# Graph network on one core: streaming sums of layers 0 and 2 in 25 rounds of one target tile instead of 13 rounds of two

## The diff under test

A round now has one target tile and 13 steps, each with the windows of two source tiles; the 25th source tile shares its step with the second window of the pair of the tile with itself. There are 25 rounds. Rounds 0 to 3 are run in the nine blocks 9 to 17, six steps a block (five in the last two); from block 18 on a round takes three blocks (4, 4 and 5 steps); rounds 23 and 24 follow behind the last block. The number of steps (325), the windows read (650) and the matrix multiplications of a step stay. The accumulator `agg_02` holds two source tiles' layer-0 sums stacked on its partitions, so its addition covers 375 columns in place of 250, and the last step of a round adds in four pieces. The row sums of the counts are taken in two operations a step in place of one. The window keys are computed into a small buffer and copied to where layer 3 wants them. The counts lie in DRAM by target tile, and layer 1 reads them through a ring of ten tiles in place of one of five rounds and a fixed last one.

```diff
-BATCHES = ((0, 7), (7, 13), (13, 19), (19, 25))
+BATCHES = ((0, 7), (7, NG))
 RING = 5
-HELD = 5
+HELD = 10
+CATCH_UP = (6, 6, 6, 6, 6, 6, 6, 5, 5)
...
-    for i in range(SIX):
-        alone_block(0, i)
-        beside(i)
-    for i in range(SUB):
-        alone_block(1, i)
-        beside(SIX + i)
-    for i in range(SUB):
-        with_steps(1, SUB + i, 0, first_steps[i])
-    with engine.Fori(2, NG - 1) as m:
-        six(m)
-    for i in range(SUB):
-        with_steps(NG - 1, i, NG - 3, last_steps[i])
-    for n in (NG - 2, NG - 1):
-        for q in range(NT):
-            one_step(n, q)
+    for m in range(SUB):
+        for i in range(SUB):
+            for stage in stages:
+                stage(*block(m, i))
+            beside(m * SUB + i)
+    done = 0
+    for k, n in enumerate(CATCH_UP):
+        with_steps(SUB + k // SUB, k % SUB, [(tile_at(x // NG), x % NG) for x in range(done, done + n)])
+        done += n
+    with engine.Fori(3, 12) as mm:
+        three(mm * 2, Tile(mm * 2 - 2, mm - 1, 0))
+        three(mm * 2 + 1, Tile(mm * 2 - 1, mm - 1, 1))
+    three(NT - 1, tile_at(NT - 3))
+    for d in (NT - 2, NT - 1):
+        for s in range(NG):
+            one_step(tile_at(d), s)
     close()
...
-                    if isinstance(n, int) and n == NG - 1:
-                        sp.wait_ge(landed, NB)
-                    else:
-                        sp.wait_ge(landed, n * SIX + SIX + 1)
+                    if isinstance(t.d, int) and t.d == NT - 1:
+                        sp.wait_ge(landed, NB)
+                    else:
+                        sp.wait_ge(landed, t.d * SUB + (SUB + 1))
...
-                    sums = agg_02[:, q, :, :].rearrange("p l c -> p (l c)")
-                    nc.vector.tensor_tensor(sums, sums, out[:, 0:2 * NP], ALU.add).then_inc(flushed, 1)
+                    if s < NG - 1:
+                        sums = agg_02[:, s, :, :].rearrange("p l c -> p (l c)")
+                        nc.vector.tensor_tensor(sums, sums, out[:, 0:3 * NP], ALU.add).then_inc(flushed, 1)
+                        return
...
-                for n in range(HELD, NG - 1):
-                    sp.wait_ge(used, n - HELD + 1)
-                    sp.dma_start(held[n % HELD][:], g["counts_dram"][n, :, :, :, :]).then_inc(g["count_in"][n % HELD], 16)
+                for p in range(HELD, NT):
+                    sp.wait_ge(summed, p - HELD + 1)
+                    sp.dma_start(held[p % HELD][:], g["counts_dram"][p, :, :, :]).then_inc(g["count_in"][p % HELD], 16)
```

More of the change, by code:

```diff
@@ L1 @@
+from collections import namedtuple
 from contextlib import ExitStack
@@ L445, in in_stream @@
 def in_stream(engine, stages, beside, open_batch, step, close):
-    first_steps, last_steps = (range(0, 4), range(4, 8), range(8, 12)), (range(12, 16), range(16, 20), range(20, NT))
-    openings = [q0 for q0, _ in BATCHES]
+    slots = (range(0, 4), range(4, 8), range(8, NG))
+    openings = [s0 for s0, _ in BATCHES]
     def block(m, i):
[L454 to L465, removed]
+        return m * SUB + i, i, m
+    def one_step(t, s):
+        if s in openings:
+            open_batch(t, openings.index(s))
+        step(t, s)
+    def with_steps(m, i, steps):
         stages[0](*block(m, i))
-        for k, q in enumerate(qs):
-            one_step(n, q)
+        for k, (t, s) in enumerate(steps):
+            one_step(t, s)
             if k + 1 < len(stages):
@@ L470, in with_steps, with three @@
                 stages[k + 1](*block(m, i))
-    def six(m):
+    def three(m, t):
         for i in range(SUB):
-            with_steps(m, i, m - 2, last_steps[i])
+            with_steps(m, i, [(t, s) for s in slots[i]])
+    for m in range(SUB):
         for i in range(SUB):
-            with_steps(m, SUB + i, m - 1, first_steps[i])
-    for i in range(SIX):
-        alone_block(0, i)
-        beside(i)
-    for i in range(SUB):
-        alone_block(1, i)
-        beside(SIX + i)
-    for i in range(SUB):
-        with_steps(1, SUB + i, 0, first_steps[i])
@@ L499, in at_least, with before, slot3, slot5 @@
         engine.wait_ge(sem, value)
[L502 to L506, removed]
-        return None
-    return n - 1, NT + q - lag
-def slot3(q):
-    return 2 if q == NT - 1 else q % 2
+def before(t, s, lag):
+    if s >= lag:
+        return t, s - lag
+    if isinstance(t.d, int) and t.d == 0:
+        return None
+    return Tile(t.d - 1, t.half if t.odd else t.half - 1, 1 - t.odd), NG + s - lag
+def slot3(s):
+    return 2 if s == NG - 1 else s % 2
+def slot5(s):
+    return RING - 1 if s == NG - 1 else s % (RING - 1)
+def reused_after(s):
+    return NG if s == NG - 1 else RING if s < RING - 1 else RING - 1
 def scatter_and_sum(nc, g):
@@ L579, in scatter_and_sum @@
             "first_ready", "first_out", "pad_out", "starts_out", "landed", "normed", "h_in"))
[L580 to L581 removed]
+        keyed, made, weighed, built, copied, counted, freed, flushed, flushed_24 = (sem(n) for n in (
+            "keyed0", "made0", "weighed0", "built0", "copied0", "counted0", "freed0", "flushed0", "flushed_24"))
         counts_out = [sem(f"counts_out{i}") for i in range(2)]
@@ L650, in beside, with open_batch @@
                         sp.wait_ge(tab_in, 16)
-                def open_batch(n, f):
-                    q0, q1 = BATCHES[f]
-                    if isinstance(n, int) and n == NG - 1:
+                def open_batch(t, f):
+                    s0, s1 = BATCHES[f]
+                    if isinstance(t.d, int) and t.d == NT - 1:
                         sp.wait_ge(landed, NB)
                     else:
-                        sp.wait_ge(landed, n * SIX + SIX + 1)
+                        sp.wait_ge(landed, t.d * SUB + (SUB + 1))
                     alone(sp, g)
[L659 to L662, removed]
+                    if not (isinstance(t.d, int) and t.d == 0):
+                        sp.wait_ge(freed, t.d * NG - (NG - s1))
+                        alone(sp, g)
+                    sp.reg_load(starts[0:2 * (s1 - s0)], tab_sb[0:1, bass.ds(t.d * NW + 2 * s0, 2 * (s1 - s0))])
+                    for i in range(2 * (s1 - s0)):
                         at_row = sp.snap(starts[i], min_val=0, max_val=N_ROWS - WIN)
-                        sp.dma_start(window[:, f % 2, i // 2, i % 2, :, :].rearrange("p j e -> p (j e)")[:, 0:ROW + ROW0],
+                        sp.dma_start(window[:, f, i // 2, i % 2, :, :].rearrange("p j e -> p (j e)")[:, 0:ROW + ROW0],
                                      g["rows"][bass.ds(at_row, WIN), :].rearrange("(i j) e -> i (j e)", j=2)[:, 0:ROW + ROW0]
@@ L737, in step @@
                     act.wait_ge(made, k + 1)
[L738 to L741, removed]
+                    for e in range(4):
+                        nc.scalar.activation(weighted[0:PW, r, e, :], hot[:, r, OF_DST, 0:NP, e], ACT.Copy,
+                                             scale=window[:, f, i, e // 2, e % 2, EA_W + M_W:EA_W + M_W + 1].bitcast(F32))
@@ L753, in step @@
[L753 to L756, removed]
+                            act.wait_ge(freed, t.d * NG)
+                        nc.scalar.activation(h_now[:], at(h, t.d, D), ACT.Copy).then_inc(h_in, 1)
+                    if before(t, s, 1):
+                        copy_matrix(*before(t, s, 1))
@@ L758, in _ @@
+                    if i == 3 and not (isinstance(t.d, int) and t.d == 0 and f == 0):
+                        store_counts(*((t, 0) if f else (before(t, 0, 1)[0], 1)))
                 in_stream(act, [prepare, empty_turned], beside, nothing, step,
-                          lambda: [copy_matrix(NG - 1, NT - 1), store_counts(NG - 1, 3)])
+                          lambda: [copy_matrix(tile_at(NT - 1), NG - 1), store_counts(tile_at(NT - 1), 1)])
                 for i in range(2):
-                    act.wait_ge(counts_out[i], 16 * 2 * NG)
+                    act.wait_ge(counts_out[i], 16 * NT)
@@ L892, in open_batch @@
                                                        ALU.subtract)
+                        if f == 1:
+                            last = nc.vector.tensor_tensor(now[:, kind, normal:normal + 1, :], numbers[:, normal:normal + 1, :],
+                                                           bases[:, bass.ds(t.d, 1), NT:NW].to_broadcast([PW, 1, 2]), ALU.subtract)
                     last.then_inc(keyed, 1)
-                    dve.wait_ge(keyed, n * len(BATCHES) + (f + 1))
-                def count(n, q):
-                    f = batch_of(q)
-                    dve.wait_ge(copied, n * NT + (q + 1))
-                    if q == BATCHES[f][0]:
-                        at_least(dve, counts_out[f % 2], (n * 2 + f // 2) * 16)
-                    nc.vector.tensor_scalar(counts[:, f % 2, q - BATCHES[f][0], :, 0:NP],
-                                            ps_mat[slot3(q)][:, 1, 0:2 * NP].rearrange("p (w c) -> p w c", w=2), 1.0, 0.0, ALU.mult,
-                                            ALU.add, accum_out=rowsum[:, bass.ds(n * NT + q, 1)]).then_inc(counted, 1)
```

(94 more changed lines are left out.)

164 lines of the change are left out of this document (77 added, 87 removed).

## The computation

```python
edge_index = jnp.stack([src, dst])
h = jnp.maximum(_layernorm(x), 0.0)
x = x + layer0(h)                               # layer 0
#   row, col = src, dst; B = exp(-edge_weight); out[row] += B * h[col]
h = jnp.maximum(_layernorm(x), 0.0)
x = x + relu((segment_sum(h[src], dst) / max(deg, 1)) @ W + b)   # layer 1
h = jnp.maximum(_layernorm(x), 0.0)
#   layer 2: aggr[src] += edge_attr; out = relu([h, aggr] @ W1 + b1) @ W2 + b2
#   layer 3: msg = relu([h[dst], edge_attr] @ W1a + b1a) @ W1b + b1b,
#            agg = mean of msg by src; out = relu([h, agg] @ W2a + b2a) @ W2b + b2b
```

## The kernel as it stood

| what | value |
|---|---|
| median of 3 runs | 2046.64 us (2046.19 to 2046.69) |
| the profiled execution, its own time | 2041.21 us |
| its span in the profile | 2039.6 us |
| mean granted TensorE clock | 0.871 |
| busy share of the span, PE / DVE / ACT / POOL | 81% / 58% / 52% / 54% |

### Profiler output for the unedited kernel

How to read it: one execution, slowest core, us unless ns; L and a number is a source line. 1 busy time by engine, 2 the same in 40 slices (tenths; PEclk the granted TensorE clock), 3 DMA queues, 4 the chain that set the end, 5 groups by cost and what they waited for, 6 DMA issues and landing times. The chain is left out here.

```text
span 2039.6 us, 56464 instructions
## 1 busy us (share of the span) xinstructions
PE 1647.3 (81%) x17817; PEld 1355.2 (66%) x17817; DVE 1185.3 (58%) x3521; ACT 1065.5 (52%) x2684; POOL 1109.3 (54%) x1006
## 2 busy tenths in 40 slices
PE   3774878887878697969786979699888779999996
PEld 0673766676767576757675768587687557777774
DVE  7445545454645454545454546355544678888885
ACT  0111656565756575647565657487411146666662
POOL 0578787878788878887887888810000022222220
PEclk8555898989989898989898989798887679999998
DMA  8226545444444444444444445343571079999993
GB/s 95 53 50 145 139 125 139 133 132 133 131 133 131 133 131 133 131 132 131 133 131 133 133 130 155 94 115 94 198 265 31 16 233 295 302 305 299 305 301 114
DMA packets 318015, 311.61 MB, mean 153 GB/s; under 512 B 114330, under 2 KB 271639, under 8 KB 316006
## 3 DMA queue, kind: packets, MB, share of 16 engines
q1 hardware_dynamic: 220101, 171.97, 30.8%
q0 software_dynamic: 73200, 69.98, 14.0%
q10 hardware_dynamic: 24497, 66.84, 9.2%
HBM read 227.86 MB, written 79.87 MB: 151 GB/s over the span
## 5 line engine op out<-in xcount | busy, mean ns | idle before, releaser
L677 POOL DMA_INDIRECT sorted_rows<-rowbuf,posbuf x825 | 1014.1, 1229 | 320.7 <-issue 309.0
L1007 PE MATMUL ps_mat<-by_src,weighted 128*125 128x125 f32 x2600 | 385.2, 294 | 203.6 <-ACT by_src L741 203.3
L739 ACT ACTIVATE weighted<-one_hots,window 128x125 f32<-128x125 bf16 x1300 | 422.1, 401 | 236.4 <-DVE one_hots L1128 234.0
L1007 PEld LDWEIGHTS ps_mat<-by_src,weighted 128*125 128x125 f32 x2600 | 331.7, 200 | 247.6 <-issue 167.4
L1678 POOL DMA_DIRECT2D window<-sorted_rows x150 | 82.5, 550 | 438.8 <-issue 252.6
L1652 ACT ACTIVATE by_src<-src_hot 128x500 f32<-128x500 bf16 x325 | 216.6, 674 | 141.8 <-PE ps_msg_t L1628 97.7
L901 DVE TENSOR_SCALAR_CACHE_REDUCE counts<-ps_mat 128x250 bf16<-128x250 f32 x325 | 136.0, 418 | 210.6 <-ACT mat L724 207.5
L1128 DVE TENSOR_TENSOR one_hots<-iota,keys_of_windows 128x1000 bf16<-128x1000 f16 x325 | 220.4, 678 | 38.1 <-issue 24.9
L741 ACT ACTIVATE by_src<-one_hots 128x500 f32<-128x500 bf16 x325 | 211.9, 652 | 0.0
L1628 PE MATMUL ps_msg_t<-by_src,msg 128*64 128x125 f32 x2600 | 211.0, 283 | 0.4 <-issue 0.4
L724 ACT ACTIVATE mat<-ps_mat 125x250 f32<-125x250 f32 x325 | 119.8, 369 | 161.4 <-PE ps_mat L1011 158.5
(11 more groups left out here) (266 smaller groups left out, 2055.8 us busy)
## 6 DMA issues: line engine op xcount, KB each, us to landing
window<-sorted_rows SPq DMA_DIRECT2D x650, 99.0 KB, 2.4
window<-sorted_rows SPq DMA_DIRECT2D x500, 97.5 KB, 4.5
key_row<-key_rows ACTq DMA_DIRECT2D x77, 384.0 KB, 5.6
ea<-in_edge_attr_dram SPq DMA_DIRECT2D x75, 308.0 KB
count_ring<-counts SPq DMA_DIRECT2D x12, 1600.0 KB, 9.0
counts<-counts ACTq DMA_DIRECT2D x39, 384.0 KB
window<-sorted_rows POOLq DMA_DIRECT2D x150, 97.5 KB, 4.5
key_row<-key_rows ACTq DMA_DIRECT2D x26, 512.0 KB, 6.0
```

The costliest lines, as they stand in the source:

```text
L677: nc.gpsimd.indirect_dma_start(g["rows"], bass.IndirectOffsetOnAxis(ap=posbuf[j][:, t:t + 1], axis=0), rowbuf[j][:, t, :], None).then_inc( ...
L739: nc.scalar.activation(weighted[:, q % RING, t, :], hot[:, q % RING, OF_DST, 0:NP, t], ACT.Copy, scale=window[:, f % 2, i, t // 2, t % 2, ...
L1007: nc.tensor.matmul(ps_mat[slot3(q)][0:NP, 0, w * NP:(w + 1) * NP], weighted[:, q % RING, 2 * w + j, :], by_src[:, q % RING, 2 * w + j, :], ...
```

## Forecast, written ahead of the run

The prediction took GpSimd's scatter to bound the stream and TensorE the 119 us behind it. It summed 2046.6 - 63 + 8 + 2 + 1 = 1995 us, range 1980 to 2014.

## Measured

New time over old: 0.9761, so faster.

The kernel before took 2046.41 us (median of 4 runs), the changed one 1997.79 us (median of 4 runs, 1992.84 to 2000.77). The ratio is 0.9761, 95% interval 0.9741 to 0.9781: the change takes 48.6 us off.

What follows compares the result with a forecast made beforehand.

Steps and rivals of the forecast that it cites:

- The gain: Behind the last scatter, a TensorE-bound stretch of 119 us: 24 fewer steps at 2.63 us take 63 us off.
- The price of the six-step blocks: In blocks 9 to 17, TensorE needs 19.1 us a block against GpSimd's 16.7; 8 us given back.
- The head start: Three row buffers let TensorE run one to two blocks ahead, hiding more than half of about 18 us.
- The engine named: TensorE in blocks 9 to 17: six steps and a block's own work make 19.1 us against GpSimd's 16.7.
- its added work: On VectorE, longer addition, split count and copied keys add some 0.35 us a step to 53% busy, off the path.
- The strongest case against: Busier VectorE and denser window reads slow every scatter by 5%: 66 us return, about 2061 us; slower given 0.03.
- the openings and the last step's pieces: In the tail behind the stream, batch openings and the last step's four pieces cost about 2 us.
- 1 us more was forecast: Layer 1's ring moves as much data as before; 1 us was added for it.

## Afterwards

### Why the time came out as forecast, and why one term of the sum did not

**The gain: right in mechanism and size.** The forecast was that a stretch of 119 us behind the last scatter, bound by TensorE at 2.63 us a step, loses 24 of its steps, 63 us. Measured from the last scatter's start to the stream's last addition, it went from 118.7 to 56.0 us, 62.7 us less, and the steps in it from 46 to 22. This is the main cause of the outcome: two rounds of 13 steps instead of two of 25 stand behind the stream. With nothing caught up and three rounds (39 steps) behind it, the kernel still took 2002.8 us, so most of the gain comes from the finer rounds themselves. The third round cost only 20.3 us there: its first reads went out at 1294.7 us, 44 us before the last scatter, and only 6 more steps were left behind that scatter. A round of two tiles holds back 25 steps until the later rows are there; a round of one tile holds back 13.

**The price of the six-step blocks: the step that failed.** The forecast had the scatter give back 8 us, because TensorE needs 19.1 us for such a block against 16.7 us, with more than half of the lack hidden by three row buffers. The last scatter came 20.7 us later, 2.6 times as much. Three things were wrong.

- The sum: nine blocks at 2.4 us are 21.6 us, not about 18, and only seven of the nine have six steps, which is 16.8 us.
- The head start hid next to nothing: in 200 to 400 us GpSimd issued 118 scatters in place of 131, and 13 at 1.52 us are 19.8 us.
- The engine named was not the one that ran out first. With a third of TensorE's instructions of a step (8 of 24) left out in those blocks, GpSimd issued 91 scatters in 240 to 390 us, against 87 in the changed kernel and 99 in the one before; the last scatter stayed at 1354.8 us and the time at 1999.3 us. With five steps a block instead of six, and every operation kept, TensorE was busier (94% against 92%), yet 97 scatters were issued, the last one started at 1337.3 us and the time was 1982.3 us.

**What they did wait for.** The window buffer has two halves. A half can be filled again only when its last step's sums are done; then 12 or 14 reads are issued one after another, at 0.54 to 0.62 us each on average (14 in 8.69 us), and some 4 us later they have landed, while the other half's six or seven steps are used up. So a round took 42.0 us in the stretch where rounds catch up. Six steps a block leave it 13/6 x 16.7 = 36.1 us, five leave it 13/5 x 16.7 = 43.4, the later loop 50: only the six-step blocks are too dense, which is what the runs showed. Seven of them hold 42 steps, 3.2 rounds, and 3.2 x 5.9 = 19 us is the lack by this cycle, an estimate close to the 20.7 us measured. Such a wait can cost clock too: after TensorE had been busy for only 1.00 of 4 us, its granted clock was 0.60 over the next 4 us. VectorE waited 17.8 us for window reads in 240 to 390 us and GpSimd 19.5 us for positions. With half of the reads left out there, a round took 38.6 us and the kernel 1987.3 us; with the same reads in four batches of a round instead of two, the last scatter started at 1339.8 us and the kernel took 1978.9 us, 18.9 us less than the change alone. Either way 95 scatters were issued in 240 to 390 us, 8 of the 12 that were missing. The waits for reads are thus the greater part; for the rest TensorE, 96% busy in both runs, is the likely cause but was not tested by itself. Its demand was put a little high: the 2.63 us a step hold idle time of the tail, and by busy time alone six steps and a block's work are 6 x 2.42 + 3.3 = 17.8 us, the same as 6/13 of the 38.6 us round. Against 16.7 us that lacks 1.1 us a block, some 8 us in seven blocks, an estimate. That this equals the forecast's 8 us is luck, as the forecast had it from a larger lack and a head start.

On such waits the Trainium skill, page "DMA: Bandwidth & Descriptors", section "Anatomy of one DMA — SWDGE (gpsimd) path", says that DMA engines do not wait on semaphores: a wait is served by the sequencer that issues, before it dispatches. The trace agrees: it is the issuing queue that waited, 61.2 us in 240 to 390 us for TensorE's sums, and the reads could not be queued ahead of a free half.

**VectorE: right.** The forecast left its added work off the path. Its share in the loop rose from 53% to 61%, while GpSimd kept 66 scatters per 100 us; with the longer additions and split counts taken out the kernel took 2005.5 us, no less than 1997.8, and issued the same 87 scatters in 240 to 390 us.

**The strongest case against: did not come.** It was that every scatter slows by 5%. The median of one was 1190 ns against 1187.

**The sum.** Forecast: 63 - 8 - 2 - 1 = 52 us less. The profiled executions show 62.7 - 20.7 = 42.0 us less at the end of the stream, 5.4 us less up to the end of layer 1's sums, and 4.4 us more in the rest, together 43.0; the medians, 48.6. Beside the forecast's terms: the stretch behind the scatter lost 62.7 us where the forecast, with 2 us for the openings and the last step's pieces, had 61; the give-back was 12.7 us larger; up to the end of layer 1's sums it was 5.4 us less where 1 us more was forecast, with the cause not traced; and the rest had no term and cost 4.4 us. That leaves the profiled executions 9 us short of the forecast. Of these, 5.6 us are spread between executions, nearly all from the kernel before, whose profiled execution took 2041.2 us, against its median of 2046.4. So the time of 1997.8 us lies 3 us from the forecast by luck in good part: a give-back mis-sized by 12.7 us was met by small terms the other way and by that spread.

### What to carry to other kernels

Where a stage behind a producer holds the end, cut it by how many steps must wait for the last rows, and first look at what finer rounds give without any rescheduling. Before packing more steps into a period, compute the cycle of each refilled buffer (time until it is free, plus the issues one after another, plus landing) beside the busy time of the engines: at 42.0 us against 36.1 us it bound, although TensorE at 92% looked like the culprit. Here an engine near full that at times stood idle for reads was relieved by splitting the refill into smaller batches (1997.8 to 1978.9 us, with the same buffer), and not by taking a third of a step's TensorE instructions away (1999.3 us).

### What the runs showed of the hardware

A batch of 14 window reads, each from an address in a register, took the issuing queue 7.79 to 8.73 us, 0.56 to 0.62 us a read, although a read's own issue instruction lasts 0.33 us at the median and up to 1.15 us in the batch that starts at 243.18 us:

```profile
L664 SPq DMA_DIRECT2D window<-sorted_rows x14: 332/333/1148, 243.2 to 251.5; - x14
```

The DMA engines' share of 52% in 240 to 390 us is an average over bursts. From 246 to 254 us, in and just behind this batch, they were busy 92% and moved 254 GB/s. So the turnaround of a half buffer held both the issuing and nearly full DMA engines, and which of them sets its length is not shown. I had priced window reads at nothing, as their bytes did not change.

TensorE's pauses for reads showed in its clock: busy for 1.00 of the 4 us from 254 us on, it was granted 0.60 from 258 to 262 us and 0.95 from 262 to 264 us. In the two kernels whose reads came sooner the granted clock in 240 to 390 us was 1.00, against 0.97.
